# Two layer norms of a graph network: the inverse roots in 11 VectorE operations in place of 14

### What is the reference?

```python
# first block: gated messages along edges, then a node update
messages = gelu(edge_input @ mW1 + mb1) @ mW2 + mb2     # edge_input = [x[src], edge_attr_32]
gates = sigmoid(gelu(edge_input @ gW1 + gb1) @ gW2 + gb2)
aggregated = segment_sum(messages * gates, dst)
h = x + gelu([x, aggregated] @ uW1 + ub1) @ uW2 + ub2
g = (h - mean(h)) * rsqrt(var(h) + 1e-5) * ln_g + ln_b
x1 = layernorm(x + g)                                   # (v - mean) / sqrt(var + 1e-5)
# second block: attention along edges, one more norm
score = exp(clip(sum_per_head(K[src] * Q[dst] / sqrt(12) * E), -5, 5))
h_out = segment_sum(V[src] * score, dst) / (segment_sum(score, dst) + 1e-6)
out = layernorm(x1 + h_out)
```

### What was edited?

The chain is made of a guess, then one third-order step and one Newton step, in place of three Newton steps. With w = guess^2 * v, the third-order step takes guess * (w * (w - 10/3) + 5), which is 8/3 of the new root, and 0.375 is folded into the Newton step. The separate addition of eps is left out: D * EPS is added where the sums of squared deviations are made. The third root of the node stage takes its variance from the second root in another way, and the operations are placed anew.

```diff
@@ -833,35 +833,39 @@
             def rows_of(t, s):
                 return t[:, s, :].rearrange("p (j f) -> p j f", j=NJ)
 
-            def norm_op(k, apart, squares, var, with_eps, guess, half, done, base, root=None):
-
-
-
-                gi, vi = guess.bitcast(I32), with_eps.bitcast(I32)
+            def norm_op(k, apart, squares, made, var, guess, half, root, done, base):
+
+
+
+                gi, vi = guess.bitcast(I32), var.bitcast(I32)
                 dve.wait_ge(done, base + k)
                 if k == 0:
                     ins = dve.scalar_tensor_tensor(apart, apart, 0.25, apart, ALU.mult, ALU.mult)
                 elif k == 1:
-                    ins = dve.scalar_tensor_tensor(var[0], squares, 1.0 / D, apart, ALU.mult, ALU.add)
+                    ins = dve.scalar_tensor_tensor(made, squares, 1.0 / D, apart, ALU.mult, ALU.add)
                 elif k == 2:
-                    ins = dve.tensor_scalar(with_eps, var[1], EPS, None, ALU.add)
+                    ins = dve.tensor_scalar(gi, vi, 1, None, ALU.arith_shift_right)
                 elif k == 3:
-                    ins = dve.tensor_scalar(gi, vi, 1, None, ALU.arith_shift_right)
+                    ins = dve.tensor_scalar(gi, gi, -1, MAGIC, ALU.mult, ALU.add)
                 elif k == 4:
-                    ins = dve.tensor_scalar(gi, gi, -1, MAGIC, ALU.mult, ALU.add)
-                elif k % 3 == 2:
-                    ins = dve.scalar_tensor_tensor(half, guess, -0.5, guess, ALU.mult, ALU.mult)
-                elif k % 3 == 0:
-                    ins = dve.tensor_tensor(half, half, with_eps, ALU.mult)
+                    ins = dve.tensor_tensor(half, guess, guess, ALU.mult)
+                elif k == 5 or k == 9:
+                    ins = dve.tensor_tensor(half, half, var, ALU.mult)
+                elif k == 6:
+                    ins = dve.scalar_tensor_tensor(half, half, -10.0 / 3.0, half, ALU.add, ALU.mult)
+                elif k == 7:
+                    ins = dve.scalar_tensor_tensor(guess, half, 5.0, guess, ALU.add, ALU.mult)
+                elif k == 8:
+                    ins = dve.scalar_tensor_tensor(half, guess, -0.5 * 0.375 ** 3, guess, ALU.mult, ALU.mult)
                 else:
-                    ins = dve.scalar_tensor_tensor(guess if root is None else root, half, 1.5, guess, ALU.add, ALU.mult)
+                    ins = dve.scalar_tensor_tensor(root, half, 1.5 * 0.375, guess, ALU.add, ALU.mult)
                 ins.then_inc(done, 1)
 
 
             for t, value in ((bn, 1.0), (nv, 1.0), (mdif, 0.0), (sqs, 1.0), (mean, 0.0)):
                 dve.memset(t[:], value).then_inc(stats_step, 1)
             dve.wait_ge(stats_step, 5)
-            NORM_OPS = 14
+            NORM_OPS = 11
             NSTEPS = NORM_OPS + 5
 
             def root_base(i):
@@ -877,15 +881,13 @@
                 s = i % 2
 
                 def norm(k):
-                    root = None
                     if k == NORM_OPS - 1:
                         if i >= 5:
                             dve.wait_ge(x1_made, i - 4)
                         if i >= 6:
                             dve.wait_ge(out_made, i - 5)
-                        root = nscale[:, s, :, :]
-                    norm_op(k, mdif[:, :, :], sqs[:, :, :], (nv[:, 0:2, :], nv[:, :, :]), nvar[:, :, :],
-                            nroot[:, :, :], nhalf[:, :, :], root_step, root_base(i), root)
+                    norm_op(k, mdif[:, :, :], sqs[:, :, :], nv[:, 0:2, :], nv[:, :, :],
+                            nroot[:, :, :], nhalf[:, :, :], nscale[:, s, :, :], root_step, root_base(i))
 
                 if i < NGROUPS:
                     dve.wait_ge(update_summed, i + 1)
@@ -932,10 +934,10 @@
                         dve.wait_ge(root_step, done)
                         dve.scalar_tensor_tensor(nshift[:, s, :], mean[:, 0, :], -1.0, nscale[:, s, 1, :], ALU.mult, ALU.mult).then_inc(norms_ready, 1)
 
-                        dve.tensor_tensor(nv[:, 2, :], nv[:, 1, :], nscale[:, s, 1, :], ALU.mult).then_inc(root_step, 1)
+                        dve.scalar_tensor_tensor(nv[:, 2, :], nscale[:, s, 1, :], -EPS, nscale[:, s, 1, :], ALU.mult, ALU.mult).then_inc(root_step, 1)
                     else:
                         dve.wait_ge(root_step, done + 1)
-                        dve.tensor_tensor(nv[:, 2, :], nv[:, 2, :], nscale[:, s, 1, :], ALU.mult).then_inc(root_step, 1)
+                        dve.tensor_scalar(nv[:, 2, :], nv[:, 2, :], 1.0 + EPS, None, ALU.add).then_inc(root_step, 1)
 
                 if with_y:
                     dve.wait_ge(y_made, i - 1)
@@ -945,18 +947,19 @@
                         if j == NJ - 1:
                             b.then_inc(y_measured, 1)
                     if draining:
-                        norm(NJ + j) if j < 6 else scales(j - 6)
-                    elif j < 3:
-                        norm(NJ + 3 + j)
-                    elif j < 5:
-                        scales(j - 3)
+                        if j < 3:
+                            norm(NJ + j)
+                        elif j < 5:
+                            scales(j - 3)
+                    elif j < 2:
+                        scales(j)
                 if i < NGROUPS:
                     dve.wait_ge(h_measured, i + 1)
                 if with_y:
                     dve.wait_ge(y_measured, i - 1)
                 dve.wait_ge(root_step, done + 2)
                 dve.tensor_tensor(mdif[:, :, :], bn[:, :, :, 1], bn[:, :, :, 4], ALU.subtract).then_inc(root_step, 1)
-                dve.tensor_tensor(sqs[:, :, :], bn[:, :, :, 2], bn[:, :, :, 5], ALU.add).then_inc(root_step, 1)
+                dve.scalar_tensor_tensor(sqs[:, :, :], bn[:, :, :, 2], D * EPS, bn[:, :, :, 5], ALU.add, ALU.add).then_inc(root_step, 1)
                 dve.wait_ge(norms_ready, i + 1)
                 dve.wait_ge(root_step, done + 3)
                 dve.scalar_tensor_tensor(mean[:, 0, :], mdif[:, 1, :], -0.5, bn[:, 1, :, 1], ALU.mult, ALU.add).then_inc(root_step, 1)
@@ -970,8 +973,8 @@
 
                 def norm(k):
                     if 2 <= i < EGROUPS + 2:
-                        norm_op(k, cdif[:, :], csqs[:, :], (cv[:, :], cv[:, :]), cvar[:, :], croot[:, :],
-                                chalf[:, :], croot_step, i * 18 - 33)
+                        norm_op(k, cdif[:, :], csqs[:, :], cv[:, :], cv[:, :], croot[:, :],
+                                chalf[:, :], croot[:, :], croot_step, (i - 2) * 15 + 3)
 
                 with_edges = i < EGROUPS
                 with_mean = 1 <= i < EGROUPS + 1
@@ -987,7 +990,7 @@
 
                     dve.tensor_tensor(csum[:, :], cbn[:, :, 1], cbn[:, :, 4], ALU.add).then_inc(croot_step, 1)
                     dve.tensor_tensor(cdif[:, :], cbn[:, :, 1], cbn[:, :, 4], ALU.subtract).then_inc(croot_step, 1)
-                    dve.tensor_tensor(csqs[:, :], cbn[:, :, 2], cbn[:, :, 5], ALU.add).then_inc(croot_step, 1)
+                    dve.scalar_tensor_tensor(csqs[:, :], cbn[:, :, 2], D * EPS, cbn[:, :, 5], ALU.add, ALU.add).then_inc(croot_step, 1)
                 if with_edges:
                     dve.wait_ge(e_summed, i + 1)
                     dve.wait_ge(kq_made, i + 1)
@@ -1032,12 +1035,12 @@
                         b = dve.bn_stats(cbn[:, j, :], yc[:, 1 - s, j, :])
                         if j == EJ - 1:
                             b.then_inc(cstats_step, 1)
-                    norm(9 + j)
+                    if j < 2:
+                        norm(9 + j)
                 if with_edges:
                     dve.wait_ge(score_made, i + 1)
                     dve.wait_ge(v_summed, i + 1)
                     dve.scalar_tensor_tensor(ps[0:DH, 6, :], ps[0:DH, 6, :], bvs[:, 0:1], score[:, :], ALU.add, ALU.mult).then_inc(weighed, 1)
-                norm(13)
                 if with_edges:
                     dve.wait_ge(weighed, i + 1)
                     dve.wait_ge(cmask_loaded[s], per_slot(i))
@@ -1050,9 +1053,9 @@
                 if with_norm:
                     if i >= 4:
                         dve.wait_ge(fin_made, i - 3)
-                    dve.wait_ge(croot_step, i * 18 - 36 + 17)
+                    dve.wait_ge(croot_step, (i - 2) * 15 + 14)
                     dve.tensor_copy(cscale[:, s, :], croot[:, :]).then_inc(croot_step, 1)
-                    dve.wait_ge(croot_step, i * 18 - 18)
+                    dve.wait_ge(croot_step, (i - 2) * 15 + 15)
                     dve.scalar_tensor_tensor(cshift[:, s, :], csum[:, :], -0.5, croot[:, :], ALU.mult, ALU.mult).then_inc(cnorm_ready, 1)
 
             for i in range(0, EGROUPS + 2):
```

More of the change, by code:

```diff
@@ L131, in build @@
         mean, mdif, sqs, nv = (sb(n, [P, k, NJ]) for n, k in (("mean", 1), ("mdif", 2), ("sqs", 2), ("nv", 3)))
-        nvar, nroot, nhalf = sb("nvar", [P, 3, NJ]), sb("nroot", [P, 3, NJ]), sb("nhalf", [P, 3, NJ])
+        nroot, nhalf = sb("nroot", [P, 3, NJ]), sb("nhalf", [P, 3, NJ])
         nscale, nshift = sb("nscale", [P, 2, 3, NJ]), sb("nshift", [P, 2, NJ])
```

(2 more changed lines are left out.)

### What does the profiler show before the change?

How to read it: one execution, slowest core, us unless ns; L and a number is a source line. 1 busy time by engine, 2 the same in 40 slices (tenths; PEclk the granted TensorE clock), 3 DMA queues, 4 the chain that set the end, 5 groups by cost and what they waited for, 6 DMA issues and landing times. The chain is left out here.

```text
span 1261.7 us, 19496 instructions
## 1 busy us (share of the span) xinstructions
PE 984.8 (78%) x4628; PEld 598.3 (47%) x4628; DVE 942.3 (75%) x4244; ACT 690.0 (55%) x1522; POOL 940.3 (75%) x984
## 2 busy tenths in 40 slices
PE   5789999979889998898989305888777787878780
PEld 2334444438767777776777203444333333333330
DVE  3435454545999999999999832999787777768783
ACT  2345555532678878778787642555444444444441
POOL 6757777777776777777777777777777777777777
PEclk9899999987999889989899657999797988878885
DMA  5976656443576767777777452333232222222220
GB/s 125 197 183 186 181 180 183 104 140 103 180 215 220 231 212 226 219 221 227 208 227 220 136 153 59 89 86 89 76 84 72 77 75 74 74 74 75 74 67 29
DMA packets 131956, 178.16 MB, mean 141 GB/s; under 512 B 75126, under 2 KB 76853, under 8 KB 131842
## 3 DMA queue, kind: packets, MB, share of 16 engines
q1 hardware_dynamic: 97741, 130.13, 35.0%
q0 software_dynamic: 31360, 46.18, 15.4%
q10 hardware_dynamic: 2740, 0.60, 0.3%
HBM read 101.31 MB, written 77.56 MB: 142 GB/s over the span
## 5 line engine op out<-in xcount | busy, mean ns | idle before, releaser
L355 POOL DMA_INDIRECT wide<-in_x,src_i x196 | 185.3, 945 | 75.3 <-issue 56.5
L399 POOL DMA_INDIRECT out<-wide,put_at x196 | 192.8, 984 | 59.9 <-issue 57.5
L364 POOL DMA_INDIRECT agg_d<-wide,put_at x196 | 188.6, 962 | 64.9 <-issue 57.9
L392 POOL DMA_INDIRECT node_work<-agg_d,src_i x196 | 188.0, 959 | 59.7 <-issue 55.8
L380 POOL DMA_INDIRECT wide<-agg_d,dst_at x196 | 185.4, 946 | 59.7 <-issue 51.8
L665 ACT ACTIVATE node_work<-node_work,nshift,nscale 128x96 f32<-128x96 f32 x392 | 145.6, 454 | 87.8 <-DVE nshift L933 87.7
L711 ACT ACTIVATE nT<-ps 96x512 f32<-96x512 f32 x99 | 56.8, 591 | 145.8 <-PE ps L418 143.6
L518 PE MATMUL ps<-uW2s,nT 97*128 97x96 f32 x784 | 100.8, 283 | 39.1 <-ACT nT L685 39.1
L808 DVE SCALAR_TENSOR_TENSOR ps<-hidden,ps 96x512 f32<-96x512 f32 x49 | 33.9, 692 | 127.0 <-ACT hidden L644 127.0
L418 PE MATMUL ps<-ident,node_work 128*96 128x128 f32 x196 | 35.5, 311 | 112.3 <-DMA node_work<-agg_d,src_i 112.3
L518 PEld LDWEIGHTS ps<-uW2s,nT 97*128 97x128 f32 x784 | 94.1, 196 | 47.0 <-ACT nT L685 46.8
(11 more groups left out here) (156 smaller groups left out, 2256.1 us busy)
## 6 DMA issues: line engine op xcount, KB each, us to landing
agg_d<-zeros SPq DMA_DIRECT2D x40, 480.0 KB
x_in<-in_x SPq DMA_DIRECT2D x49, 384.0 KB, 3.2
node_work<-agg_d SPq DMA_DIRECT2D x49, 384.0 KB
agg_d<-node_work SPq DMA_DIRECT2D x49, 384.0 KB
out<-node_work SPq DMA_DIRECT2D x49, 384.0 KB, 5.3
mask<-cont_d SPq DMA_DIRECT2D x49, 208.0 KB
mask<-cont_d SPq DMA_DIRECT2D x49, 192.0 KB, 3.3
ea<-in_edge_attr SPq DMA_DIRECT2D x48, 192.0 KB
```

What stands on the lines that cost most here:

```text
L355: pool.indirect_dma_start(rows[:, g * EJ + j, :], None, x, rows_at(src_i, g, j)).then_inc(xs_gathered[g % 2], 16)
L364: pool.indirect_dma_start(agg_d, rows_at(put_at, g, j), rows[:, g * EJ + j, :], None).then_inc(agg_added[g % 2], 16)
L392: pool.indirect_dma_start(ahead[:, g % AHEAD, j, :], None, x1_d, rows_at(src_i, g, j)).then_inc(x1s_gathered[g % 2], 16)
L399: pool.indirect_dma_start(out, rows_at(put_at, g, j), rows[:, g * EJ + j, :], None, bounds_check=N - 1, oob_is_err=False).then_inc(out_sca ...
```

### How long did it take before?

| | |
|---|---|
| time, median of 3 runs | 1266.37 us (1264.78 to 1266.87) |
| profiled execution | 1263.53 us, span 1261.7 us |
| GpSimd (POOL) | 940.3 us busy, 75%, 984 instructions |
| VectorE (DVE) | 942.3 us busy, 75% |
| TensorE (PE) | 984.8 us busy, 78% |
| ScalarE (ACT) | 690.0 us busy, 55% |
| VectorE busy, stretch 450 to 550 us (node stage) | 97.72 us of 100 |
| VectorE busy, stretch 1000 to 1100 us (attention stage) | 77.19 us of 100 |
| GpSimd busy, the same two stretches | 75.76 and 76.24 us of 100 |

### What was expected?

The prediction took GpSimd's 980 serial indirect DMAs as the bound; VectorE's savings became slack, summing to 0 us on the path, perhaps 1 us either way, giving 1265.8 us, range 1263.2 to 1268.0.

### What happened to the run time?

Change in run time: +0.32%.

The kernel became slower: 1270.14 us median (1267.73 to 1272.39, 12 runs) against 1266.16 us (1264.24 to 1267.95, 12 runs), a ratio of 1.0032 with a 95% interval of 1.0023 to 1.0041, or 4.0 us. The forecast was 1265.8 us and no change. The profiled execution has a span of 1267.9 us, 6.2 us above the profile before; a part of that is not the change, since GpSimd's instructions read 2 to 3 ns longer in this trace also in passes that were left alone (their shortest 943 ns in L392, against 940), and 3 ns on each of 980 are 2.9 us.

What follows compares the result with a forecast made beforehand.

Steps and rivals of the forecast that it cites:

- GpSimd bounds the kernel: Whole kernel: 980 indirect DMAs issued one after another, 1.25 us apart, make 1225 us of a span of 1262.
- the attention stage is indifferent: Edge stage: GpSimd sets the pace, so two or three saved VectorE operations of about 0.15 us go to idle time.
- perhaps 1 us either way: GpSimd's instructions: VectorE's traffic stretches them, changing the time on the path by perhaps 1 us up or down.
- a sum of 0: Critical path: VectorE's savings in both stages become slack or idle time, so the path changes by 0 us.
- the way to the slower side: Node stage: shortened chain stalls VectorE 0.4 us more per group, last store at 763 us; slower by over 0.2%: chance 0.04.
- some 35 us: Node stage: it may end by up to 53 x 0.66 us sooner, but nothing waits for that.
- The named 1270 us: Whole kernel: about this time if the last store of node rows moves from 742 to 763 us, past GpSimd's arrival.

### Why was the prediction wrong?

**The main cause.** The shorter VectorE step of the node stage slows down GpSimd, which sets the end. With the new roots in the node stage alone the kernel took 1.0051 of the kernel before (1.0032 to 1.007), and with them in the attention stage alone 0.9996 (0.9986 to 1.0005). Two things in GpSimd's stream grow with it.

The first is lengthened instructions. The eight operations per step that make y (x plus the result of the first norm, which the second norm takes) read two tensors from SBUF; a GpSimd indirect DMA instruction that meets them at some phases takes 1.03 to 1.15 us in place of 0.94 to 0.96. Before, the step was 8.74 us, seven spacings of GpSimd's instructions (1.2485 us), and the engines held a phase in which such meetings left them at 0.94. With three operations fewer it is 8.3 us, 13 instructions per two steps, and 33 of the 392 instructions beside that stage were long, against 9; GpSimd's busy time in them rose by some 4.2 us. All 33 overlap with y. With y's second tensor taken from PSUM no instruction of the changed kernel was long.

The second is pauses. With y's second tensor from PSUM in both kernels, the changed one still took 1264.26 us and the other 1260.30: the same 4.0 us apart, with no difference left in GpSimd's busy time, and with pauses of 7.0 against 2.2 us in their profiles. With the node stage's stores cut to an eighth as well, they took 1260.81 and 1258.88 us. Pauses as the source of the rest are argued from these profiles and not shown.

The two do not add up to a settled account. Y from SBUF cost the changed kernel 3.5 us with the stores cut (1264.29 against 1260.81), but only about 2 us with all stores (a ratio of 1.0032 against 1.0016, in different rounds), and the kernel before 1.1 us (1261.41 against 1260.30). So the lengthened instructions may be anything from a quarter to most of the 4.0 us that the change lost.

**Right: GpSimd bounds the kernel.** It issued 980 indirect DMAs, and beside the node stage and behind it no wait for VectorE was over 0.3 us, before and after. VectorE lost 25.7 us of busy time and the kernel gained nothing from it. The node stage did end earlier, into slack.

**Right: the attention stage is indifferent.** The new roots there alone measured 0.9996 of the kernel before (0.9986 to 1.0005). The new roots in the node stage alone measured 1.0051 (1.0032 to 1.007).

**Wrong: "perhaps 1 us either way" for VectorE's traffic stretching GpSimd's instructions.** The prediction let the saved VectorE time go to slack and added this term to a sum of 0; it is the step that failed. It was in the sum at about a quarter of the 4.0 us that were lost, with no sign and with no row behind its size. In the changed kernel's profile the stretching alone came to some 4.2 us of GpSimd's busy time, and GpSimd's pauses, which the sum left out, went from 5.0 to 7.4 us. In the kernel before the stretching hardly showed, because the two engines ran in a fixed phase: the mean of the x1 gather by dst was 946 ns with a least of 940. That mean held for that phase alone. It should have been asked what the mean becomes when the step is no longer a multiple of GpSimd's spacing; both numbers, 8.74 and 1.25 us, could be read from the trace before. The Trainium skill, "SBUF — State Buffer", section "Who interferes with whom", says that a VectorE instruction with two SBUF inputs contends with a GpSimd instruction that reads SBUF, and one with at most one SBUF input outside certain modes does not. The runs agree: 33 long instructions of 392 in the changed kernel with both tensors in SBUF, none in it with one of them in PSUM. By that rule alone the change, which leaves y as it is, would have looked neutral; the phase decides how often the rule bites.

**Wrong: the way to the slower side.** A VectorE step longer by 0.4 us, past GpSimd's arrival at 760 us, was named. The opposite happened: the step shortened by 0.44 us, the x1 stores gained slack (the last one started at 712.64 us in place of 739.39, against "some 35 us" sooner at most in the prediction), and the loss came with the shortening. The named 1270 us was met by luck, on another path. The kernel before with its third Newton step simply left out in the node stage, so old operations and fewer of them, took 1.0056 of its time (1.004 to 1.0072). So the new arithmetic, the 8-element tensor_scalar included, is not to blame.

**What pads it back.** Three filler operations per node step in the changed kernel brought the 8.74 us and the clean x1 gather back, but the time only to 1.0022 of the kernel before. In the scatter pass 15 instructions were still long, and GpSimd's pauses in the profile were the longest of all, 5.9 and 3.0 us; but that execution was also the slowest of its kernel.

**What stays open.** GpSimd pauses at two fixed places, at its 310th indirect DMA and before the first gather of x1 rows by dst. For the first the profile names no cause. In the second GpSimd's sequencer loads a table from SBUF into registers; the first of these loads took 2.06 to 3.35 us in three profiles with the old node stage, 3.81 to 4.30 in four with the shorter step, and 2.10 to 2.17 in three with the stores cut. In single profiles the two pauses together were 5.0 and 2.2 us in the kernel before and with the new roots in the attention stage alone, and 7.4, 4.4 and 3.9 in the changed kernel, with the new roots in the node stage alone and with the old chain cut short; with y from PSUM 2.2 in the old kernel and 7.0 in the new one. That fits pauses under DMA traffic as a second part of the loss. But the ranges overlap, and with one profile per kernel it is not shown that the change lengthens them, nor how much of the 4.0 us they are. Even with the stores cut and y from PSUM the medians stood 1.9 us apart. Why only some phases of y lengthen an instruction was not settled either.

### What carries over to other kernels?

An engine off the critical path can cost time by getting faster, if it shares something with the engine that is on it: compare the period of its loop with the spacing of the other's instructions, and treat a mean duration measured in one fixed phase as valid for that phase only. When GpSimd issues indirect DMAs back to back and bounds the kernel, look at VectorE runs with two tensors in SBUF beside it: moving one of the two to PSUM removed the lengthened instructions here, though only about half of the time lost. When a fix removes a mechanism, measure it in both kernels: the pair here stayed 4.0 us apart and so showed a second part of the loss. Saving small VectorE operations won nothing here, in either stage.

### What did the runs show of the hardware?

- An indirect DMA instruction of GpSimd, 0.94 us (gather) or 0.96 us (scatter into the aggregate) as a rule, took up to 1.15 us beside VectorE operations with two tensors in SBUF. Over the seven profiles with y from SBUF 157 instructions of the two passes were long, and all of them overlap with such operations; in the four with y's second tensor from PSUM two were, both beside the last group, whose y still came from SBUF.
- Two engines that meet in this way can fall into a fixed ratio of periods by themselves: 7 to 1 at a step of 8.74 us, and 13 to 2 at 8.3 us.
- A GpSimd instruction stream of indirect DMAs paused at the same instruction in every kernel, between 1.8 and 5.9 us.
- A load from SBUF into registers of GpSimd's sequencer took 2.06 to 4.30 us at its first use with the full DMA traffic of the node stage (DMA share 0.71 to 0.76), and 2.10 to 2.17 us at a share of 0.51 to 0.52.
